# Transposing the first batch's rows, queries and keys on TensorE as f32 instead of by DMA on f16 halves

### What does this kernel compute?

```python
def reference(x, log_dt, B, inv_A_real, A_imag, wq, wk, wv, wo, w8, wscale, bias):
    h = s4d_kernel(log_dt, x, B, inv_A_real, A_imag, 1024)    # (16, 128, 1024)
    a = layernorm(h)
    q, k, v = rotary(a @ wq.T), rotary(a @ wk.T), a @ wv.T    # 32 heads of 32
    p = softmax(where(causal, q @ k.T * 32 ** -0.5, -1e30))   # per batch and head, T = 128
    h = h + (p @ v) @ wo.T
    f = layernorm(h)
    iscale = max(abs(f), axis=-1) / 127
    d = round(f / iscale).astype(int8) @ w8                   # (1024, 1024) int8
    return h + d * iscale * wscale + bias
```

### What does the change do?

For the first half of the first batch alone, the rows are no longer split into halves and transposed by DMA. TensorE transposes the f32 rows against an f32 identity into the four banks of `sc` (PSUM); ScalarE copies PSUM into the high half of the transposed tile, and VectorE writes the low half as PSUM minus high. The same is done for the first queries and the first keys. The order of work on TensorE becomes: rows transposed, queries, first half of the keys' products, queries transposed, rest of the keys, first half of the values, keys transposed, rest of the values, scores. The identity is 128 more columns of the constants, loaded into a buffer of the probabilities at the start of the second stage. Four transposes for the rows, one for the queries and one for the keys leave SyncE's queue, and the load of the second batch's rows, with the loads behind it, waits for the rows' transposes on TensorE.

```diff
+        ident = pr[:, 0, 0]
             def load_kernel(b):
                 if b == 1:
-                    for half_low in first_x_low:
-                        sp.wait_ge(half_low, 1)
+                    sp.wait_ge(first_x_turned, 2)
...
-            for hf in range(2):
-                first_normed_turned(hf)
+            sp.dma_start(ident, consts[:, C_COLS:C_COLS + P]).then_inc(ident_in, 16)
             load_kernel(1)
...
-            queries_turned(0, 0)
-            keys_turned(0, 0)
...
             inverse_root(0, 0)
-            low(hs_(xs[:, 1], 1), hs_(kl, 1), hs_(xs[:, 0], 1), first_x_high, 2, first_x_low[1])
-            queries_low(0, 0)
-            keys_low(0, 0)
...
+            def first_low(parts, high, high_rdy, n, bank, done):
+
+                dve.wait_ge(high_rdy, n)
+                dve.tensor_tensor(parts, sc[:, bank], high, ALU.subtract).then_inc(done, 1)
...
             first_normed()
-            first_normed_low()
+            for hf in range(2):
+                first_low(xt[:, 1, 4 * hf:4 * hf + 4], xt[:, 0, 4 * hf:4 * hf + 4], first_x_high, hf + 1, hf, first_x_low)
             queries_rotated(0, 0)
+            first_low(qt[:, 0, 1], qt[:, 0, 0], q_high, 1, 2, q_low)
             keys_rotated(0, 0)
+            first_low(kt[:, 0, 1], kt[:, 0, 0], k_high, 1, 3, k_low)
...
             for hf in range(2):
-                act.wait_ge(first_x_rdy, hf + 1)
-                act.activation(hs_(xs[:, 0], hf), hs_(kl, hf), ACT.Copy).then_inc(first_x_high, 1)
+                act.wait_ge(first_x_turned, hf + 1)
+                act.activation(xt[:, 0, 4 * hf:4 * hf + 4], sc[:, hf], ACT.Copy).then_inc(first_x_high, 1)
             act.wait_ge(coef_rdy, 6)
             queries_sine(0, 0)
-            queries_high(0, 0)
+            act.wait_ge(first_q_turned, 1)
+            act.activation(qt[:, 0, 0], sc[:, 2], ACT.Copy).then_inc(q_high, 1)
             keys_sine(0, 0)
-            keys_high(0, 0)
+            act.wait_ge(first_k_turned, 1)
+            act.activation(kt[:, 0, 0], sc[:, 3], ACT.Copy).then_inc(k_high, 1)
...
-            queries(0, 0)
-            keys(0, 0)
+            def turned(src, bank, done):
+
+                for c in range(4):
+                    last = pe.transpose(sc[:, bank, c], src[:, c * P:(c + 1) * P], ident)
+                last.then_inc(done, 1)
+
+            first, second = range(4), range(4, NA)
+            pe.wait_ge(ident_in, 16)
+            for hf in range(2):
+                pe.wait_ge(first_x_rdy, hf + 1)
+                turned(hs_(kl, hf), hf, first_x_turned)
+            for hf, ks in enumerate((first, second)):
+                pe.wait_ge(first_x_low, hf + 1)
+                products(0, 0, 1, x_high_of, x_low_of, q_full, ks)
+            products(1, 0, 0, x_high_of, x_low_of, k_full3, first)
             pe.wait_ge(q_rot, 1)
-            values(0, 0)
+            turned(qr[:, 0], 2, first_q_turned)
+            products(1, 0, 0, x_high_of, x_low_of, k_full3, second)
+            products(2, 0, 1, x_high_of, x_low_of, v_full, first)
+            pe.wait_ge(k_rot, 1)
+            turned(qr[:, 1], 3, first_k_turned)
+            products(2, 0, 1, x_high_of, x_low_of, v_full, second)
```

More of the change, by code:

```diff
@@ L241, in _ @@
                 sp.dma_start(par[:, 3:5], B.rearrange("t p h -> p t h")).then_inc(params_in, 16)
-                sp.dma_start(cst[:], consts).then_inc(consts_in, 16)
+                sp.dma_start(cst[:], consts[:, 0:C_COLS]).then_inc(consts_in, 16)
                 def matrix(m):
@@ L630, in vit_block @@
         x_rdy, x_high, x_low, x_turned = sem("x_rdy"), sem("x_high"), sem("x_low"), sem("x_turned")
-        first_x_rdy, first_x_high = sem("first_x_rdy"), sem("first_x_high")
-        first_x_low, first_x_turned = [sem("first_x_low0"), sem("first_x_low1")], [sem("first_x_turned0"), sem("first_x_turned1")]
+        first_x_rdy, first_x_high, first_x_low = sem("first_x_rdy"), sem("first_x_high"), sem("first_x_low")
+        ident_in, first_x_turned, first_q_turned, first_k_turned = sem("ident_in"), sem("first_x_turned"), sem("first_q_turned"), sem("first_k_turned")
+        ident = pr[:, 0, 0]
         q_full, q_sin, q_rot = sem("q_full"), sem("q_sin"), sem("q_rot")
@@ L731, in store @@
                 sp.dma_start(out[b], stream(b)[:]).then_inc(stored, 16)
[L733 to L737, removed]
             def normed_turned(b):
@@ L965, in first_normed @@
                     normed(0, 0, hs_(kl, hf), hs_(kl, hf)).then_inc(first_x_rdy, 1)
-            def first_normed_low():
-                dve.wait_ge(first_x_high, 1)
-                dve.tensor_tensor(hs_(xs[:, 1], 0), hs_(kl, 0), hs_(xs[:, 0], 0), ALU.subtract).then_inc(first_x_low[0], 1)
+            def first_low(parts, high, high_rdy, n, bank, done):
+                dve.wait_ge(high_rdy, n)
+                dve.tensor_tensor(parts, sc[:, bank], high, ALU.subtract).then_inc(done, 1)
             def kernel_normed(b):
@@ L1162, in normed_high @@
                 act.wait_ge(x_rdy, b)
[L1163 to L1167, removed]
+                need(act, x_turned, 16 * (b - 1))
                 act.activation(xs[:, 0], kl[:], ACT.Copy).then_inc(x_high, 1)
@@ L1184, in queries_high @@
                 act.wait_ge(q_rot, n + 1)
-                need(act, q_turned, 16 * n)
+                need(act, q_turned, 16 * (n - 1))
                 act.activation(qs[:, 0, 0], qr[:, 0], ACT.Copy).then_inc(q_high, 1)
@@ L1190, in keys_high @@
                 act.wait_ge(k_rot, n + 1)
-                need(act, k_turned, 16 * n)
+                need(act, k_turned, 16 * (n - 1))
                 act.activation(qs[:, 1, 0], qr[:, 1], ACT.Copy).then_inc(k_high, 1)
@@ L1213, in outputs_high @@
                 if (b, hf) == (LAST, 1):
-                    act.wait_ge(q_turned, 16 * 2 * NB)
+                    act.wait_ge(q_turned, 16 * (2 * NB - 1))
                 else:
@@ L1295, in queries @@
             def queries(b, hf):
[L1296 to L1300, removed]
                 if b:
@@ L1318, in scores @@
             def scores(b, hf):
-                pe.wait_ge(q_turned, 16 * (2 * b + hf + 1))
-                pe.wait_ge(k_turned, 16 * (2 * b + hf + 1))
+                if (b, hf) == (0, 0):
+                    pe.wait_ge(q_low, 1)
+                    pe.wait_ge(k_low, 1)
+                else:
+                    pe.wait_ge(q_turned, 16 * (2 * b + hf))
+                    pe.wait_ge(k_turned, 16 * (2 * b + hf))
                 need(pe, p_rdy, WAVES * b + 4 * hf)
@@ L1458 @@
         args.append(nc.dram_tensor(f"in_{name}", a.shape, _mybir.dt.from_np(a.dtype), kind="ExternalInput").ap())
-    cst = _np.zeros((128, C_COLS), _np.float32)
+    cst = _np.zeros((128, C_COLS + 128), _np.float32)
+    cst[:, C_COLS:] = _np.eye(128)
     cst[:, C_MASK:C_MASK + 128] = _np.triu(_np.full((128, 128), MASKED), 1)
```

### What did one profiled run look like?

One profiled execution on the slowest core, in us unless ns is written; L12 is line 12 of the kernel. 1 busy time (PEld: TensorE's weight loads), 2 busy tenths in 40 slices (PEclk: granted clock), 3 DMA queues, 4 the chain that ended last, 5 costly groups with the idle time before them and its releaser, 6 DMA issues.

```text
span 1055.0 us, 19172 instructions
## 1 busy us (share of the span) xinstructions
PE 923.5 (88%) x7200; PEld 492.8 (47%) x7200; DVE 727.5 (69%) x1394; ACT 464.3 (44%) x1030; POOL 531.6 (50%) x548
## 2 busy tenths in 40 slices
PE   1666868486699999999999999999999999999985
PEld 0355758233344444444444445444444444444432
DVE  7999998237657666767676666757676766666565
ACT  7565444134444444445444434343454434444430
POOL 3198879415544545545455444454545445454441
PEclk9898888787899999999999999999999999999988
DMA  9611333364364857475756667565747475756561
GB/s 349 253 59 49 114 105 110 125 180 100 61 155 96 153 88 151 82 161 103 141 112 136 120 133 131 109 131 101 155 86 151 99 150 96 140 108 117 115 113 57
DMA packets 335563, 131.69 MB, mean 125 GB/s; under 512 B 289008, under 2 KB 323568, under 8 KB 335216
## 3 DMA queue, kind: packets, MB, share of 16 engines
q1 hardware_dynamic: 335472, 130.47, 55.7%
HBM read 42.35 MB, written 16.78 MB: 56 GB/s over the span
## 4 chain that ended last, share of the span: by engine, by line
PE 65%; DMA 4%; DVE 4%; ACT 3%; SPq 2%; issue 2%; POOL 1%; ACTq 0%; DVEq 0%
PE pj L1279 55%; PE pj L1346 5%; PE sc L1327 2%; DVE wt L1081 1%; PE ops L1337 1%; DMA pt<-psp 1%; PE ops L1339 1%; ACT pr L1205 1%; PE ops L1338 1%; DMA ot<-osp 1%; DMA xt<-xs 1%; DMA kt<-qs 1%; POOL psp L875 1%; SPq L765 1%; ACT wt L1224 1%
## 5 line engine op out<-in xcount | busy, mean ns | idle before, releaser
L1279 PE MATMUL pj<-wt,xt 128*128 128x512 f16 x2304 | 518.7, 382 | 18.6 <-DMA xt<-xs 18.6
L1279 PEld LDWEIGHTS pj<-wt,xt 128*128 128x128 f16 x2304 | 219.5, 98 | 275.8 <-DMA xt<-xs 14.8
L875 POOL TENSOR_TENSOR psp<-pr,psp 128x512 f16<-128x512 f32 x128 | 153.4, 1199 | 330.3 <-ACT psp L1209 330.3
L1205 ACT ACTIVATE pr<-sc,negmax 128x128 f32<-128x128 f32 x512 | 145.4, 368 | 310.5 <-DVE negmax L1048 310.5
L1279 PE MATMUL pj<-wt,ot 128*128 128x512 f16 x768 | 174.4, 384 | 1.0 <-DMA ot<-osp 1.0
L1044 DVE TENSOR_TENSOR sc<-sc,cst 128x512 f32<-128x512 f32 x128 | 88.1, 688 | 85.6 <-PE sc L1327 85.6
L1279 PEld LDWEIGHTS pj<-wt,ot 128*128 128x128 f16 x768 | 73.7, 99 | 87.4 <-issue 6.1
L588 PE MATMUL ps_k<-wf,fa 128*128 128x128 f32 x368 | 71.2, 304 | 39.8 <-DVE wt L331 39.8
L314 POOL TENSOR_SCALAR wt<-wt,wscl 128x1024 f32<-128x1024 f32 x24 | 74.7, 3113 | 43.6 <-ACT wt L517 43.5
L1046 DVE TENSOR_REDUCE negmax<-sc 128x4 f32<-128x512 f32 x128 | 88.5, 692 | 4.4
L875 POOL TENSOR_TENSOR qs<-qr,qs 128x512 f16<-128x512 f32 x64 | 74.2, 1170 | 18.8 <-ACT qs L1186 11.6
(11 more groups left out here) (153 smaller groups left out, 1246.7 us busy)
## 6 DMA issues: line engine op xcount, KB each, us to landing
k_dram<-kst SPq DMA_DIRECT2D x32, 256.0 KB, 2.0
kl<-k_dram SPq DMA_DIRECT2D x16, 512.0 KB, 4.3
hb<-k_dram SPq DMA_DIRECT2D x15, 512.0 KB, 4.5
out<-hb SPq DMA_DIRECT2D x15, 512.0 KB, 3.2
wt<-in_L_attn_wq SPq DMA_DIRECT2D x8, 512.0 KB, 7.0
wt<-in_L_attn_wk SPq DMA_DIRECT2D x8, 512.0 KB, 17.0
wt<-in_L_attn_wv SPq DMA_DIRECT2D x8, 512.0 KB, 16.3
kl<-in_L_attn_wo SPq DMA_DIRECT2D x8, 512.0 KB, 3.6
```

Of the source, the lines that this page charges most:

```text
L875: pool.tensor_tensor(out_, full, high, ALU.subtract).then_inc(done, 1)
L1205: last = act.activation(pr[:, g % 2, j], sc[:, w % 4, j], ACT.Exp, bias=negmax[:, w, j:j + 1])
L1279: last = pe.matmul(pj[:, bank], a(k), wt[:, m, k, hf, part], start=(k, n) == (0, 0), stop=(k, n) == (NA - 1, 2))
```

### What were the times without the change?

| | |
|---|---|
| time, median of 3 runs (lowest to highest) | 1053.19 us (1051.29 to 1053.81) |
| the profiled execution: its time, and the span of its trace | 1056.83 us, 1055.0 us |
| PE (TensorE) busy | 923.5 us, 88% |
| VectorE, ScalarE, GpSimd busy | 69%, 44%, 50% |
| chain that ended last, by engine | PE 65%, DMA 4%, DVE 4%, ACT 3%, SPq 2% |
| granted TensorE clock, slices 8 to 11 of 40 (26.4 us each) | 0.7, 0.8, 0.9, 0.9 |

### Did it help?

New time over old: 0.9957, so close to no change.

The changed kernel took 1049.72 us (median of 20 runs) against 1054.31 us for the kernel before, as many runs on the same chip: a ratio of 0.9957, 95% interval 0.9946 to 0.9968, so 3.4 to 5.7 us less. Single runs scatter by 7 to 8 us, so one pair of traces says little of the end: the profiled run of after took 1048.82 us, that of before 1056.83 us. Positions early in a trace are far steadier: in two traces of the changed kernel, whose runs took 1048.82 and 1051.86 us, the waves of the first 13 batches lie within 0.3 us of each other.

A forecast was written before the change was run, and what follows sets the result against it. Not TensorE's throughput but the first batch's single chain, with transfers in it twice, was taken as the bound. Scores at 201.3 + 6.8 + 12.9 = about 221.0 against 224.85, 3.9 us earlier, nearly all kept: 1049.0 us, range 1046.2 to 1051.6.

The forecast's parts named there:

- transfers stand twice: First batch's chain: products start only at 202.97 us behind transposed rows, scores at 224.85 behind queries' and keys' transposes.
- SyncE's queue held for 6.45 us: Before the first scores: the queries' transpose holds the queue 6.45 us, the keys' transpose takes 4.66 us more.
- 1.7 us were forecast before the products: First batch's rows: ready at 198.4 us, transposed on TensorE and copied, so products start near 201.3, 1.7 us earlier.
- the four f32 transposes: Rows' transposes before the first products: 298 ns each, 1.2 us for four, perhaps twice that at half clock.
- The queries' products were to gain a little: First batch's 24 queries' matmuls: 7.0 us before, partly a slow start that earlier transposes may shorten a little.
- the f32 transposes further on: Between queries' products and scores: two groups of transposes add 2.5 us to the 10.35 us of keys and values.
- Nearly all: Behind the first scores: waves move along with nearly all of the 3.9 us; TensorE's fixed work keeps it to the end.
- The way to the other side: Rival, first batch: half-clock transposes over 0.6 us each, shift lost in waves' waits, about 1054.5 us; no separate chance given.

### Why was the prediction right?

**What was in the way.** The prediction held that the first batch runs as one chain in which transfers stand twice, 4.1 us before the first products and again before the scores, and that taking them out pays. That is what happened, and it is the main cause of the outcome: in the trace the scores of the first batch start 5.74 us earlier, counted from the first rows' statistics, 1.91 us of it before the first products and 3.73 us between the first sine, ScalarE's step behind the queries' products, and the scores.

**Why the second wait was so long.** The prediction named SyncE's queue held for 6.45 us without saying by what. It was some 5 MB of weight loads, issued ahead of the queries' transpose: that took 10.4 us from issue to landing, where its kind takes 3.3 us. With only the order of transposes and loads turned round in the kernel before, the scores came 2.4 us and the first maxima of the scores' rows, VectorE's step behind them, 3.0 us earlier, so the queue was nearly half of the first batch's gain; but the total time stayed at 0.9995 of before (0.9979 to 1.0011), since the next transpose, of the probabilities, then waited 10.7 us behind the same loads. The Trainium skill's page "DMA: Bandwidth & Descriptors", section "Queues, rings and completion order", has it that each DMA engine takes the descriptors of a ring in order; both traces agree with that. Taking the transposes out of the queue helps without an earlier start of the loads: with the queries and keys alone moved to TensorE, and the loads no earlier than before, the first maxima came 3.9 us earlier and the last wave of that batch 4.3 us.

**The sum.** 1.7 us were forecast before the products, 1.9 came. There the four f32 transposes were priced about right, at 1.2 us against 1.10 us measured, at a granted clock of 0.50. The queries' products were to gain a little from earlier transposes; they took 6.98 us instead of 7.08, next to nothing, as the clock was still granted at 0.50 when they began. The term that was mis-sized is the f32 transposes further on: priced at 298 ns each by an f32 matmul's mean, 2.5 us for the two groups between queries and scores. They took 0.44 us for each group of four, 0.88 us together; with every transpose done twice the scores came only 1.36 us later. So the scores moved by 5.7 us and not by 3.9.

**Why the time still came out near the forecast.** Two errors went against each other, so the closeness of the number is in part luck. "Nearly all" of the gain in the first batch was to reach the end. The shift, that is how much earlier than before an event comes, held through the first batch (6.3 us at its last wave), but fell to 5.0 us by the third batch. There the next rows' transpose stands behind three loads of 512 KB and takes 8.4 us, where it took 6.9 us in the kernel before. With two of these loads moved behind it, the shift in the third batch was 6.9 us; the same edit gained 1.3 us at that place in the kernel before too, so about 0.9 of the 1.3 us lost there is put down to this transpose. The time with that edit, 1048.02 us against 1048.79, is too close to tell a gain. The measured 4.6 us (3.4 to 5.7) is near the 5.0 us that are left. The forecast of 1049.0 us lies 4.2 us below the 1053.19 us it started from, a little more than its own 3.9 us of shift, and the kernel before took 1054.31 us in the longer series; it was met by 1049.72 us, but with a transposing cost too high and a loss behind it that was not foreseen.

**The way to the other side.** Transposes at over 0.6 us each did not come: eight at the lower clock took 1.94 us together. Nor was the first batch's shift lost in its waves, which would have left about 1054.5 us: it went from 5.9 us at the first maxima to 6.3 us at the last wave.

**What stays open.** How the shift becomes time is not shown throughout. With the rows alone or the queries and keys alone on TensorE, the first batch moved by about 4 us each, but the time by only 1.4 and 1.2 us, with intervals of about 1.3 and 1.5 us to either side. For the rows alone the trace shows the loss: the shift is 4.4 us at the end of the first batch, 3.0 in the third and 1.6 at the start of the 13th, where three traces of the whole change have 5.1 to 6.0. For the queries and keys alone it does not: 4.9 us are left at that place, but the trace is of one of the fastest of its runs (1049.87 us, median 1053.39). What takes the shift away in the middle batches was not found. Part of the scatter of single runs comes from later still: two traces of the changed kernel agree within 0.3 us through 13 batches and end 2.6 us apart.

### What carries over to other kernels?

A transfer that a chain waits for costs what stands ahead of it in its queue, not what it costs by itself; look at its issue-to-landing time against the median of its kind before you blame the transfer. Here, moving it ahead of the bulk loads only named the next victim (3.0 us earlier at the first maxima, nothing in the time), while taking it off the queue removed the wait. And where an engine comes out of idle time at the head of a chain, look at its granted clock: here it was 0.50 for the first products, and twelve matmuls whose result nobody uses, the halves ordered by when they are ready, and two loads moved behind a transpose were worth about as much again as the change itself (1042.90 us with all of them, 1048.79 us for the change alone, 1055.01 us before).

### What did the hardware show that was not expected?

Four f32 transposes of 128x128 back to back take 0.44 us of a chain at the granted clock of 1.00, while the profile's mean for one is 273 ns: the mean of this overlapping group overstates its cost on the chain by more than two times. The eight transposes before the first products, 1.94 us at a granted clock of 0.50, did not spare the products their slow beginning (6.98 us for 24, against 5.18 us at the upper clock), whereas twelve f16 matmuls ahead did: all 36 products behind them took 7.94 us instead of 9.47. In a version that also had the two later loads moved, the same twelve matmuls ran longer at the lower clock (5.28 us instead of 4.48; the granted clock was 0.61 from 198 to 200 us, where it was 0.95 without that move). They ended after the rows were ready, and the scores came 7.58 us earlier than before instead of 8.44.
